# Layer 0 attention: first operands from fourfold weight columns, DMA issues reordered, filler matmuls taken out

### What does this kernel compute?

```python
def _L0_attn_ref(x, wq, wk, wv, wo):
    H = 16
    HD = D // H
    q = (x @ wq.T).reshape(b, s, H, HD).transpose(0, 2, 1, 3)
    k = (x @ wk.T).reshape(b, s, H, HD).transpose(0, 2, 1, 3)
    v = (x @ wv.T).reshape(b, s, H, HD).transpose(0, 2, 1, 3)
    scores = jnp.einsum('bhqd,bhkd->bhqk', q, k) / np.sqrt(HD)
    scores = jnp.where(causal, scores, -jnp.inf)
    prob = jax.nn.softmax(scores, axis=-1)
    out = jnp.einsum('bhqk,bhkd->bhqd', prob, v)
    return out.transpose(0, 2, 1, 3).reshape(b, s, d) @ wo.T

x = L0_attn_x                                   # (2, 1024, 256), float32
x = x + _L0_attn_ref(_layernorm(x), L0_attn_wq, L0_attn_wk, L0_attn_wv, L0_attn_wo)
x = x + _L0_ffn_ref(_layernorm(x), L0_ffn_w1, L0_ffn_w3, L0_ffn_w2)   # w1, w3, w2 made ternary
...
```

### What does the change do?

- The host repeats the 64 columns of the query weights and of the key weights of the first four heads, each head's 16 columns four times. Four "triple" projections of 128 output rows for the first 512 positions then give the stacked layout directly. ScalarE writes the rounded high part with a sign for each partition, VectorE adds the projection times 0 or 1 to it, which leaves high or low in each row. They replace the projection of quad 0, half 0, and its DMAs.
- The order of projections is new (values come eighth to eleventh), each projection is in two parts between which other work can stand, and unit 0's maxima are taken pair of heads by pair of heads as soon as their operands are there.
- The weights that the first projections need come after half of x; the other DMA issues are reordered; `put_max` of units 0 and 1 is issued by ACT.
- The sums of magnitudes move from DVE to ACT, behind the last projections but one; the scales are computed before the maxima of units 2, 4 and 5.
- Products of ones stay only at the end of the layer.

The core of the diff:

```diff
...
+    turns, outs, part = [], [], 0
...
-    loaded = lambda u: (12500.0, 20000.0, 37000.0, 37000.0, 55000.0)[u] if u < 5 else 0.0
+
+    def loaded(u, i):
+        if u == 0:
+            n = 1 if maxes[0][i][3] == 0 else 4
+            return evacuated[n] if len(evacuated) > n else None
+        return (0.0, 20500.0, 36000.0, 36000.0, 54000.0)[u] if u < 5 else 0.0
+
...
         choices = []
...
-            start = max(pe, evacuated[next_project - 4] if next_project >= 4 else 0.0)
-            choices.append((start, 3, "project", None))
+            start = max(pe, evacuated[next_project - 4] if next_project >= 4 and part == 0 else 0.0)
...
-            pending.append((max(now, 12000.0), 0, scales[0]))
+        if scales and u >= 2 and i == 0 and len(scales) > 5 - u - (u == 2):
+            pending.append((now, 0, scales[0]))
...
         start, _, kind, what = min(choices, key=lambda c: (c[0], c[1]))
-        if next_project == projections and (next_couple == 0 or next_mix == len(groups)) and start - pe > BUSY + HOP:
-            order.append(("busy", int((start - pe - HOP) / BUSY)))
         if kind == "project":
-            order.append(("project", next_project))
-            if next_project in (0, 3):
-                order += [("sum", n) for n in ((0, 1) if next_project == 0 else (2,))]
-            pe = start + 1860.0
-            act = max(act, pe + HOP) + 600.0
-            evacuated.append(act + 900.0)
-            next_project += 1
+            start -= 300.0
+        count = int((start - pe - HOP) / BUSY)
+        if next_project == projections and count > 0 and next_mix == len(groups):
+            if next_mix == len(groups):
+                order.append(("busy", count, last_unit + 1))
+            elif groups[next_mix][0] < 2 and groups[next_mix][1] == 0 and (next_mix == 0 or 0 in out_at):
...
-        MAXES = [max_parts(half) for half in range(HALVES)]
+        MAXES = [max_parts(half) for _, half in UNITS]
...
         Q, K = range(2)
-        QK, V = range(2)
-        PROJECTIONS = [(QK, 0, 0), (V, None, 0), (V, None, 1), (QK, 0, 1), (V, None, 2), (V, None, 3)]
-        PROJECTIONS += [(QK, quad, half) for quad in range(1, QUADS) for half in range(HALVES)]
+        QK, V, TRIPLE = range(3)
+        PROJECTIONS = [(TRIPLE, K, 0), (TRIPLE, Q, 0), (TRIPLE, K, 1), (QK, 0, 1), (TRIPLE, Q, 1)]
+        PROJECTIONS += [(QK, 1, 0), (QK, 1, 1), (V, None, 0), (V, None, 1), (V, None, 2), (V, None, 3)]
+        PROJECTIONS += [(QK, quad, half) for quad in range(2, QUADS) for half in range(HALVES)]
         NP = len(PROJECTIONS)
         split_items = [n for n, (w, _, _) in enumerate(PROJECTIONS) if w != V]
...
+        tripled = lambda pair: split_nth[PROJECTIONS.index((TRIPLE, Q, pair))]
+        part_nth = {PROJECTIONS[n][1:]: split_nth[n] for n in split_items if PROJECTIONS[n][0] == QK}
...
         LAST_NORM = psum[:, 4:6, :]
         WARM = 40
-        SPREAD = {0: [(0, 0, (0, 1))], 1: [(0, 0, (2, 3))], 2: [(0, 1, range(QUAD))], 3: [(1, 0, (0,))], 4: [(1, 0, (1,))],
-                  5: [(1, 0, (2,))], 6: [(1, 0, (3,))], 7: [(1, 1, (0, 1))], 8: [(1, 1, (2, 3))]}
+        SPREAD = {3: [(0, (0, 1))], 4: [(0, (2, 3)), (1, range(QUAD))]}
...
                     sp.dma_start(x[:, 2 * n:2 * n + 2, :], x_dram[:, 2 * n:2 * n + 2, :]).then_inc(arrived, 16)
-                    if n in (1, 3):
-                        sp.dma_start(weights[n // 2], weights_dram[n // 2]).then_inc(weight_in[n // 2], 16)
+                    if n == 1:
+                        sp.dma_start(signs_of[:, :], tables_dram[3]).then_inc(signs_in, 16)
+                        sp.dma_start(weights[2], weights_dram[2]).then_inc(weight_in[2], 16)
+                for n in range(2):
+                    sp.dma_start(weights[n], weights_dram[n]).then_inc(weight_in[n], 16)
                 for to, of in zip(stage, tables_dram):
                     sp.dma_start(to, of).then_inc(tables_in, 16)
+                def load_raw(n):
+                    sp.dma_start(raw[n][:, :], ternary[n][0].rearrange("p a b -> p (a b)")).then_inc(raw_in[n], 16)
+
+                load_raw(0)
+                load_raw(1)
+                for part in range(2):
+                    move(sp, 0, (1,), Q, part)
+                def move_quad(quad, which):
+                    for part in range(2):
+                        move(sp, quad, (0, 1), which, part)
+
+                move_quad(1, Q)
+                move_quad(1, K)
                 sp.wait_ge(ones_set, 1)
+                sp.wait_ge(low_done, tripled(1))
                 for par in range(2):
                     at = TILE * par + MAX_ROW
                     sp.dma_start(k3[at:at + 2, :, :].rearrange("r h (s n) -> r (h s) n", n=P).bitcast(FP32),
                                  ones[0:2, :].unsqueeze(1).broadcast_to([2, PAIRS * SEQ // P, P])).then_inc(ones_in, 16)
-                for n in range(3):
-                    sp.dma_start(raw[n][:, :], ternary[n][0].rearrange("p a b -> p (a b)")).then_inc(raw_in[n], 16)
-                for half in range(HALVES):
-                    for part in range(2):
-                        move(sp, 0, (half,), Q, part)
+                load_raw(2)
+                move_quad(2, Q)
+                move_quad(2, K)
                 sp.dma_start(wo_sb, wo0).then_inc(wo_in, 16)
-
-                def move_quad(quad, which):
-                    for part in range(2):
-                        move(sp, quad, (0, 1), which, part)
-
-                move_quad(1, Q)
-                put_max(sp, 0, (1,))
-                move_quad(1, K)
-                for u in range(1, NU):
...
                         return
+                    if w == TRIPLE:
+                        which, pair = PROJECTIONS[n][1:]
+                        dve.wait_ge(signs_in, 16)
+
+                        dve.wait_ge(high_done, split_nth[n])
+                        nc.vector.scalar_tensor_tensor(triple_of(which, pair), proj_bank(n), signs_of[:, 2 + which:3 + which],
+                                                       signed[2 * pair + which], ALU.mult, ALU.add).then_inc(low_done, 1)
+                        return
                     high, low = (part_of(quad, part)[:, own_cols(half)] for part in range(2))
...
                     normalise_rows(nc, dve, rows, group, xn[group])
                 for kind, *rest in ORDER:
-                    if kind == "project":
-                        split(*rest)
-                    elif kind == "sum":
-                        sum_magnitudes(*rest)
+                    if kind == "project" and rest[1] == 1:
+                        split(rest[0])
                     elif kind == "item":
                         n = number[tuple(rest)]
...
                             .then_inc(values_copied, 1)
+                    elif w == TRIPLE:
+                        if n == 0:
+                            act.wait_ge(signs_in, 16)
+                        nc.scalar.activation(signed[2 * at + quad].bitcast(FP32R), proj_bank(n), ACT.Copy, scale=signs_of[:, quad:quad + 1])\
+                            .then_inc(high_done, 1)
                     else:
...
-                    if kind == "project":
-                        evacuate(*rest)
-                        if rest[0] == 0:
+                    if kind == "sum":
+                        n = rest[0]
+                        act.wait_ge(raw_in[n], 16)
+                        nc.scalar.activation(ternary[n][1], raw[n][:, :], ACT.Abs, accum_out=sums[:, n:n + 1])\
+                            .then_inc(summed, 1)
+                    elif kind == "project" and rest[1] == 1:
+                        evacuate(rest[0])
+                        if rest[0] + 1 == SECOND_TURN:
                             high_rows(nc, act, rows, 1, NORM_BANKS[1])
-                        for half, part, heads in SPREAD.get(rest[0], ()):
-                            move(act, 0, (half,), K, part, heads)
+                        for part, heads in SPREAD.get(rest[0], ()):
+                            move(act, 0, (1,), K, part, heads)
...
-                            put_max(act, 0, (0,))
                         exps(*rest)
                     elif kind == "mix":
...
                             if u == LAST:
                                 root_rows(nc, act, next_rows, 0)
+                    elif kind == "item" and rest[0] == "turn" and rest[1] < 2:
...
                             pe.wait_ge(rows["high_ready"], 2)
-                        if i == 0:
+                        if of == 0:
+                            pe.wait_ge(low_done, tripled(MAXES[0][i][3]))
+                        elif i == 0:
...
@@ -759,44 +802,51 @@
                     for _ in range(count):
                         nc.tensor.matmul(psum[:, bank, 0:P], ones[:, :], ones[:, :], start=True, stop=True)
...
-                    if n < 2:
+                    if part == 0 and n in (0, 3):
                         pe.wait_ge(weight_in[w], 16)
-                    bank = proj_bank(n)
```

(104 more changed lines are left out.)

54 lines of the change are left out of this document (26 added, 28 removed).

### What does the profiler show before the change?

One profiled execution on the slowest core, in us unless ns is written; L12 is line 12 of the kernel. 1 busy time (PEld: TensorE's weight loads), 2 busy tenths in 40 slices (PEclk: granted clock), 3 DMA queues, 4 the chain that ended last, 5 costly groups with the idle time before them and its releaser, 6 DMA issues. The chain is left out here.

```text
span 413.2 us, 7004 instructions; the slowest of 8 cores (407.4 to 413.2 us)
## 1 busy us (share of the span) xinstructions
PE 376.7 (91%) x2642; PEld 235.7 (57%) x2642; DVE 290.2 (70%) x495; ACT 218.4 (53%) x369; POOL 130.3 (32%) x112
## 2 busy tenths in 40 slices
PE   8989898999999997978899899499999999999986
PEld 8754544345445343526688677356456565565575
DVE  2657758777787882214757588439999999997863
ACT  1322241576776767474555557277465465678421
POOL 0009994000000000000366013037564574587300
PEclk9999655599999999899999899799999999999999
DMA  7675310440440000000770055604543934631010
GB/s 145 212 207 124 65 33 1 80 77 3 79 78 3 4 2 4 0 2 0 240 273 2 0 128 143 175 1 103 130 108 90 252 94 102 156 98 35 25 52 25
DMA packets 21741, 34.62 MB, mean 84 GB/s; under 512 B 5128, under 2 KB 12296, under 8 KB 21580
## 3 DMA queue, kind: packets, MB, share of 16 engines
q1 hardware_dynamic: 20908, 33.38, 32.3%
q10 hardware_dynamic: 800, 0.80, 0.8%
HBM read 14.96 MB, written 0.72 MB: 38 GB/s over the span
## 5 line engine op out<-in xcount | busy, mean ns | idle before, releaser
L603 ACT ACTIVATE a_probs<-psum 128x512 f32<-128x512 f32 (+2 forms) x160 | 80.2, 555 | 53.2 <-PE psum L670 27.8
L496 DVE TENSOR_REDUCE a_part_max<-psum 128x2 f32<-128x1024 f32 (+2 forms) x80 | 86.4, 1114 | 18.4 <-PE psum L670 9.6
L1277 ACT ACTIVATE arena<-psum 128x896 f32<-128x896 f32 (+4 forms) x48 | 38.9, 811 | 47.5 <-PE psum L1546 46.9
L1243 POOL TENSOR_TENSOR arena<-arena,keep_sb 128x128 f32<-128x128 f32 x64 | 51.2, 817 | 30.6 <-ACT arena L1299 30.6
L1367 DVE TENSOR_TENSOR arena<-arena 128x896 f32<-128x896 f32 (+6 forms) x52 | 48.2, 928 | 3.5 <-PE psum L1567 1.2
L662 PE MATMUL psum<-a_q,a_k 50*128 50x512 f32 (+3 forms) x192 | 43.7, 466 | 5.7 <-ACT a_probs L603 5.3
L752 PE MATMUL psum<-a_probs,a_values 128*17 128x512 f32 (+3 forms) x384 | 44.7, 540 | 1.4 <-ACT a_out_sb L615 1.1
L662 PE MATMUL psum<-a_k,a_q 48*128 48x512 f32 (+3 forms) x192 | 42.4, 473 | 1.9 <-DVEq L515 0.8
L1919 POOL CAST keys_hh<-arena 112x1024 fp32r<-112x1024 f32 x1 | 1.0, 1037 | 135.2 <-DMA arena<-key_aux 135.2
L662 PEld LDWEIGHTS psum<-a_q,a_k 50*128 50x128 f32 x192 | 19.6, 201 | 42.2 <-ACT a_probs L603 39.1
L1545 PE MATMUL psum<-queries,keys_hh 128*128 128x512 f32 (+4 forms) x96 | 37.0, 391 | 6.7 <-DMA queries<-a_q_low 6.0
(11 more groups left out here) (191 smaller groups left out, 690.1 us busy)
## 6 DMA issues: line engine op xcount, KB each, us to landing
keys_hh<-a_k_high SPq DMA_DIRECT2D x26, 128.0 KB, 2.3
queries<-a_q_high SPq DMA_DIRECT2D x26, 128.0 KB, 2.4
a_raw<-w SPq DMA_DIRECT2D x3, 768.0 KB, 10.0
arena<-wq SPq DMA_DIRECT2D x1, 2048.0 KB, 12.6
a_wo<-wo SPq DMA_DIRECT2D x8, 256.0 KB, 4.1
queries<-a_q_low SPq DMA_DIRECT2D x13, 128.0 KB, 2.4
keys_la<-a_k_low SPq DMA_DIRECT2D x12, 128.0 KB, 2.4
rows<-x SPq DMA_DIRECT2D x4, 256.0 KB, 8.0
```

The costliest lines, as they stand in the source:

```text
L496: nc.vector.reduce_max(part_max[:, u % 2, s, :, pair:pair + per, qb], scores, AXIS.X).then_inc(free, 1)
L603: nc.scalar.activation(to[:, pair:pair + per, par, :], ring_bank(step, per * (512 - q0)).rearrange("k (b n) -> k b n", b=per), ACT.Exp, sc ...
L1243: nc.gpsimd.tensor_tensor(part, part, keep[:, :].unsqueeze(1).broadcast_to([P, REP, OB]), ALU.mult).then_inc(masks_done, 1)
L1277: nc.scalar.activation(to, scores, ACT.Tanh, scale=1.0 / (30.0 * HD1 ** 0.5)).then_inc(tanhs_done, 1)
```

### How long did it take before?

| | us |
|---|---|
| median of 3 executions | 416.69 (416.39 to 419.4) |
| the profiled execution's own time | 414.96 |
| its span on the slowest core (core 5) | 413.2 |
| spans of cores 0 to 7 | 407.4, 408.6, 411.9, 409.7, 407.8, 413.2, 409.7, 408.6 |
| mean granted TensorE clock of cores 0 to 7 | 0.958, 0.945, 0.938, 0.95, 0.957, 0.938, 0.95, 0.95 |
| core 5: PE busy, share of the span | 376.7, 91% |
| core 5: DVE busy, share | 290.2, 70% |
| core 5: ACT busy, share | 218.4, 53% |

### What was expected?

It took TensorE to bound the slowest core, at half clock from 46 to 83 us. Taking 5 us for clock (6 to 8 us, expected partly) and start (about 1 us) together, 416.7 becomes about 411.5 us, range 404.5 to 417.5.

### What happened to the run time?

Change in run time: +2.9%.

The changed kernel takes 429.38 us (median of 4 executions, 428.11 to 432.67), the kernel before 418.04 us (416.39 to 420.09) beside it. The ratio is 1.0291, with a 95% interval of 1.0195 to 1.0387: slower by 11.3 us, where 411.5 us was forecast.

What follows compares the result with a forecast made beforehand.

Steps and rivals of the forecast that it cites:

- TensorE bounds the stage: On the slowest core TensorE is busy 12.69 of 14 us up to 46 us, then 34.93 of 37 to 83 us.
- The first unit's maxima begin near 20 us: Unit 0's operands come without DMAs, so its maxima can begin near 20 us, where they began at 31.81 us.
- The first couple comes directly behind the projections, a little earlier than before: Unit 0's transposed rows are there long before the projections end; the first couple, before at 49.96 us, follows them directly.
- Added products of 5.6 us and removed waits nearly cancel: Four triple projections add 5.6 us of TensorE work against 3.7 us idle and about 3 us products of ones; gain about 1 us.
- The denser start keeps the clock up, worth 6 to 8 us: From 46 to 83 us, 34.93 us of TensorE work would need about 22 at full clock, but VectorE holds it at 29 to 31.
- The products of ones are worth about 3 us when removed: Products of ones take about 3 us of TensorE between 45 and 50 us, counted against the added projections.
- The strongest way to the other side: TensorE's unfilled short gaps lower the clock earlier, added projections run at half clock: about 421 us; slower by over 1%: 0.12.

### Why was the prediction wrong?

**The main cause of the loss.** The change put DMA issues and small work at places in the engines' in-order lists where the first couple (the first score blocks with the maximum subtracted) came to wait for them. The largest is one load: the third array of ternary weights, 768 KB, is issued only at 52.5 us, behind the second quad's moves (24 DMA issues that copy the operands of the second group of four heads and take the sync engine from 35 to 51 us), lands 11.4 us later, and ScalarE waits 7.5 us for it with the copy of the last projection behind that wait in its list. TensorE stood still for 4.1 to 6.9 us on all eight cores before its first couple. With that wait alone taken away the kernel took 423.3 us, not 429.4; with the load issued earlier, 423.5. That is 6 of the 11.3 us, and it holds what the clock does too: with the late load core 1 was at half clock from 62 to some 90 us, with the load early only to some 83. The rest is of the same kind: 12 DMA issues on ScalarE, which held its copies back, and the two DMAs that write rows of ones into the stacked keys, issued behind the same moves. With the load early, ScalarE's issues given to GpSimd and the rows of ones early, all arithmetic left as changed, the kernel took 416.3 us, 0.9951 of before (0.9911 to 0.9992).

The early start itself brought nothing that can be measured. The mended kernel has no products of ones in its waits, and the kernel before with these alone left out took 415.0 us (0.9908 of before, 0.9870 to 0.9946). The two intervals overlap.

Point by point:

- *TensorE bounds the stage.* Right for before. After, it was idle for 2.5 us of the 14 from 32 to 46 us on the slowest core, against 1.3 before; 2.4 of these are one wait behind a copy that ScalarE's DMA issues had held back.
- *The first unit's maxima begin near 20 us.* Right: 20.99 us, before 31.81.
- *The first couple comes directly behind the projections, a little earlier than before.* This is the step that failed. The products of the projections end by 59 us, the couple starts at 66.8 on the slowest core; on the median core it starts at 65.7 and before at 50.5. The maxima were ready in time, as forecast (their rows are issued from 41.2 us), but the couple also waits until every projection is copied out of PSUM, the last one's low part included, and for the rows of ones. The new third sum in ScalarE's list, ahead of that projection's copy, and the late load in the sync engine's list were both in the diff. The prediction summed TensorE's work and didn't follow each wait of the first couple back through the queues.
- *Added products of 5.6 us and removed waits nearly cancel.* The size of the first is confirmed: with 3.8 us of them left out, the first couple moved by 3.1 us. The removed idle time was overrated, as new idle took its place (1.6 and 2.4 us behind ScalarE's DMA issues): from 12 to 46 us TensorE was idle for 5.1 us on the slowest core, and before for 3.7. Even with all placements mended the first couple starts at 55.5 us against 50.5, and unit 0 ends 6.8 us later; unit 1, whose maxima are largely taken by then, ends 2.0 us earlier (94.0 against 96.0).
- *The denser start keeps the clock up, worth 6 to 8 us.* Mostly wrong. As changed, the clock was at half (0.50, 1.2 GHz) from 70 to 90 us on the slowest core. With the placements mended it was 0.59 and 0.79 in the stretches from 55 to 70 and 70 to 90 us where the same core had 0.50 and 0.64 before: higher, but far from full, and all in all the gain was 2 us, not 5, and that includes some 3 us that taking out the products of ones is worth by itself. That a higher clock there is worth this much wasn't unreasonable: before, cores 0, 4 and 7 had a mean clock of 0.83 to 0.86 from 50 to 100 us where core 5 had 0.67, and their spans were 4.6 to 5.8 us shorter than core 5's. What failed is that the clock would stay up: its median over the cores in that stretch was 0.71 before, 0.69 as changed, and 0.80 with the placements mended.
- *The products of ones are worth about 3 us when removed.* Near in size: alone, on the kernel before, their removal gave 415.0 us, ratio 0.9908 (0.9870 to 0.9946). Where in the profile it was won isn't shown.
- *The strongest way to the other side: short gaps with nothing to fill them bring the clock down, about 421 us.* The sign came true, the mechanism didn't: the removal of the products of ones is a gain, the long gap came from a load, and the clock fell later and not earlier (at 62 us on the slowest core, before at 45).

What stays open: how the 5 us behind the load divide, and what sets when the clock falls and comes back. Leaving out half of the triples' products, moving ScalarE's issues to GpSimd, and computing the scales together each gave 422 to 423 us on top of the early load (423.5), with intervals that overlap. They move the profile by 3.1, 2.1 and 0 us at the first couple; the last unit's length then varies from 23.7 to 29.7 us between cores, as the clock falls there on some and not on others, and the executions of one kernel lie up to 4 us apart with half of the triples' products and up to 6 with the scales together, which hides differences of 1 to 2 us.

### What carries over to other kernels?

When a change moves a load, a DMA issue or a small side computation, list for the first instruction of the next stage every semaphore that it waits for, and follow each back through its engine's list: what stands ahead there, and when did that get its data? An engine that works through its list in order turns work that nobody needs yet into a wait of the critical engine. A first repair may show only part of the gain, as the next wait of the same queue takes its place; the trace names it.

### What did the runs show of the hardware?

- Four DMA issues held ScalarE for 2.66 us, about 0.67 us each; the sync engine's 24 issues of the second quad's moves took from 34.98 to 50.89 us, about 0.66 us each.
- The granted clock was at half (0.50) while TensorE was busy for 19.15 of 20 us from 70 to 90 us, and at full (1.00) while it was busy for 17.41 of 20 us from 12 to 32 us, both on the slowest core of the changed kernel.
- The clock fell to half at about 62 us whether TensorE stood still before the first couple (6.86 us on core 1 of the changed kernel) or not (0.22 us on the same core with the load early). After like waits it came back at different times: at some 73 us on core 7, after 90 on core 1.
- With ten products of ones in its waits the kernel before had a granted clock of 0.948 and 0.950 (medians of the two dies, one execution), without them 0.940 and 0.944, and was still faster by 0.9% without.
